# The softmax denominator as a 33rd value column, attention in two 64-column tiles, scores in blocks of three, small jobs in a PSUM bank of their own

**Profile.** The page is one execution under the profiler, slowest core; times in us unless marked ns, Lnnn a source line. Parts: engine busy times, 40 slices in busy tenths (PEclk is TensorE's granted clock), DMA queues, the critical chain, the costliest instruction groups (busy, mean ns, idle before and its releaser), DMA issues.

```text
span 1582.2 us, 22458 instructions
## 1 busy us (share of the span) xinstructions
PE 1408.2 (89%) x7648; PEld 507.9 (32%) x7648; DVE 967.2 (61%) x1146; ACT 836.1 (53%) x1121; POOL 202.8 (13%) x154
## 2 busy tenths in 40 slices
PE   4579999989899899999999899998989989898983
PEld 1223233323333233333333233332323333232331
DVE  4666675756657575664757666575666757575323
ACT  1025655555565555555556555555555555565652
POOL 3000020201111020110201011020111102011101
PEclk8679999999999998999999999999999999999997
DMA  5664636353553635355363545426364551531120
GB/s 163 131 138 117 119 107 133 93 133 86 122 113 116 127 93 132 86 121 114 98 137 90 139 88 121 113 86 139 83 154 83 125 118 61 110 81 45 47 68 14
DMA packets 108400, 167.82 MB, mean 106 GB/s; under 512 B 23904, under 2 KB 29808, under 8 KB 108160
## 3 DMA queue, kind: packets, MB, share of 16 engines
q1 hardware_dynamic: 79360, 114.41, 34.6%
q10 hardware_dynamic: 28928, 51.91, 10.0%
HBM read 105.39 MB, written 44.07 MB: 94 GB/s over the span
## 4 chain that ended last, share of the span: by engine, by line
PE 54%; DMA 11%; SPq 10%; DVE 9%; ACT 7%; issue 6%; ACTq 2%; POOL 0%; DVEq 0%; POOLq 0%
PE den L555 10%; PE att L545 10%; PE ring L515 8%; PE ring L456 7%; PE ring L501 7%; PE ring L449 6%; SPq L352 6%; PE ring L531 5%; DMA shift<-neg_max 4%; DVE row_max L917 4%; SPq L320 3%; ACT probs L600 3%; DMA parts_k<-split 3%; DVE x L960 1%; DMA q_stack<-shift 1%
## 5 line engine op out<-in xcount | busy, mean ns | idle before, releaser
L917 DVE TENSOR_REDUCE row_max<-ring 128x2 f32<-128x1024 f32 x512 | 619.3, 1221 | 182.3 <-PE ring L531 178.7
L600 ACT ACTIVATE probs<-ring 128x1024 f32<-128x1024 f32 x512 | 519.4, 1023 | 391.5 <-PE ring L515 382.6
L515 PE MATMUL ring<-q_stack,k_stack 51*128 51x512 f32 x1024 | 264.0, 512 | 71.4 <-DMA q_stack<-shift 39.2
L545 PE MATMUL att<-probs,values 128*32 128x512 f32 x2048 | 282.6, 625 | 2.3 <-ACT probs L600 1.8
L555 PE MATMUL den<-probs,pick 128*32 128x512 f32 x2048 | 284.4, 628 | 0.2 <-ACT den_rows L708 0.2
L531 PE MATMUL ring<-k_stack,q_stack 49*128 49x512 f32 x1024 | 224.3, 436 | 39.2 <-ACT probs L600 12.1
L515 PEld LDWEIGHTS ring<-q_stack,k_stack 51*128 51x128 f32 x1024 | 98.4, 188 | 443.7 <-issue 229.1
L531 PEld LDWEIGHTS ring<-k_stack,q_stack 49*128 49x128 f32 x1024 | 102.3, 197 | 73.9 <-ACT probs L600 24.5
L501 PE MATMUL ring<-probs2T,values 128*128 128x512 f32 x256 | 116.5, 598 | 3.5 <-issue 3.5
L794 POOL TENSOR_TENSOR xs<-xs,mask_b 128x512 f32<-128x512 f32 x32 | 40.2, 1278 | 592.3 <-ACT mask_b L719 592.3
L449 PE MATMUL ring<-xs,wq_sb 128*128 128x512 f32 x128 | 69.9, 676 | 16.7 <-DMA xs<-x_dram 8.5
(11 more groups left out here) (71 smaller groups left out, 1098.3 us busy)
## 6 DMA issues: line engine op xcount, KB each, us to landing
q_stack<-parts_q SPq DMA_DIRECT2D x192, 128.0 KB, 4.2
k_stack<-parts_k SPq DMA_DIRECT2D x192, 128.0 KB, 6.7
xs<-x_dram ACTq DMA_DIRECT2D x32, 512.0 KB, 3.8
parts_q<-split SPq DMA_DIRECT2D x32, 512.0 KB, 3.8
parts_k<-split SPq DMA_DIRECT2D x32, 512.0 KB, 3.6
ctx_v<-ctx_dram ACTq DMA_DIRECT2D x32, 512.0 KB, 3.5
ctx_k<-ctx_dram ACTq DMA_DIRECT2D x16, 512.0 KB, 5.0
mean<-raw SPq DMA_DIRECT2D x256, 32.0 KB, 2.0
```

The costliest lines, as they stand in the source:

```text
L515: last = nc.tensor.matmul(ps[:, a, :], k_stack[p][rows, PAIRS * g + pair, kb * P:kb * P + P], q_stack[p][rows, PAIRS * g + pair, :], start ...
L545: last = nc.tensor.matmul(att[32 * i:32 * i + 32, :], values[p][:, kb, head, :], probs[sub % 2][:, odd, i, :], start=(kb == 0), stop=(kb = ...
L600: nc.scalar.activation(probs[sub % 2][:, odd, 2 * pair:2 * pair + 2, :], slot("st", b, t), ACT.Exp, scale=SCALE).then_inc(exp_done.sem, 1)
L917: nc.vector.reduce_max(row_max[:, t // 16, :, t % 16], slot("mx", b + 1, t), axis=AX.X).then_inc(max_done.sem, 1)
```

**Old kernel.**

| | before |
|---|---|
| median of 3 runs | 1584.16 us (1583.45 to 1587.83) |
| profiled execution: time, span | 1584.07 us, 1582.2 us |
| TensorE (PE) busy | 1408.2 us, 89% |
| VectorE (DVE) busy | 967.2 us, 61% |
| ScalarE (ACT) busy | 836.1 us, 53% |
| GpSimd (POOL) busy | 202.8 us, 13% |
| attention products (L545) / denominators (L555), PE busy | 282.6 us / 284.4 us |
| score products (L515) / maxima products (L531), PE busy | 264.0 us / 224.3 us |

**Computes.**

```python
q, k, v = Wq @ x + bq, Wk @ ctx + bk, Wv @ ctx + bv       # 256 channels = 16 heads x 16
attn = softmax(q.T @ k / 4)                               # per head, 512 x 512
mean, ex2 = attn @ v, attn @ (v * v)
std = sqrt(relu(ex2 - mean * mean))
x1 = masked_instance_norm(x) * std + mean
q2, k2, v2 = W1q @ x1 + b1q, W1k @ ctx + b1k, W1v @ ctx + b1v   # q2, k2: 32 channels
out = softmax(q2.T @ k2) @ v2.T + x1
```

**Modification.** The values tile gets a 33rd column of ones, so that an attention product gives 16 means, 16 second moments and the denominator. Two heads are taken at once, in 64-column tiles at partitions 0 and 64; the separate denominator products are gone. The element now has 22 blocks: three jobs of the ring (scores, maxima, or one of the two large value projections), then one or two attention units of two heads, then at most one small job, which goes to a bank of its own, one at a time. Moments are copied out 8 times an element, not 4, and moved by 48 transfers, not 32; the four denominator transfers from a separate bank are gone. The value biases are added later (to the moments' result and to the output), the copies of values go from DVE to ACT, and `mean` and `ex2` have two buffers.

```diff
-        values = [sb(f"values{p}", [P, KB, HEADS, 2 * D], fp32) for p in range(2)]
-        probs = [sb(f"probs{p}", [P, 2, GROUP, T], fp32) for p in range(2)]
+        values = [sb(f"values{p}", [P, KB, HEADS, COLS], fp32) for p in range(2)]
+        probs = [sb(f"probs{p}", [P, KB, 2, T], fp32) for p in range(2)]
...
-        den = ctx.enter_context(nc.psum_tensor("den", [P, T], fp32))
+        spare = ctx.enter_context(nc.psum_tensor("spare", [P, T], fp32))
...
+            def claim_spare(b, kind, off, n):
+
+                before = job_before(SPARE_JOBS, SPARE_SEQUENCE, 1, b, kind, off, n)
+                if before is not None:
+                    k, d, m = before
+                    tally, per = FREED[k]
+                    pe.wait_ge(*tally.after(d, per * (m + 1)))
...
-            def denominators(d, sub, odd):
-
-                if sub == 0 and not odd:
-                    pe.wait_ge(*den_copied.after(d, 0))
-                for i in range(GROUP):
-                    last = nc.tensor.matmul(den[32 * i:32 * i + 32, :], pick[:, sub // 2, :], probs[sub % 2][:, odd, i, :],
-                                            start=(sub == 0 and not odd), stop=(sub == SUBS - 1 and odd == 1))
...
+            def attend(d, p, u):
+
+                h, kb = divmod(u, KB)
+                pe.wait_ge(*exp_done.after(d, u + 1))
                 if kb == 0:
-                    pe.wait_ge(*att_copied.after(d, g))
-                    if g == 0:
-                        pe.wait_ge(*v_squared.after(d, 2))
-                for i in range(GROUP):
-                    head = HALF * (i % 2) + PAIRS * g + i // 2
-                    last = nc.tensor.matmul(att[32 * i:32 * i + 32, :], values[p][:, kb, head, :],
-                                            probs[sub % 2][:, odd, i, :], start=(kb == 0), stop=(kb == KB - 1))
...
+                    pe.wait_ge(*att_copied.after(d, h))
+                    if h == 0:
+                        pe.wait_ge(*v_squared.after(d, 1))
+                for a in range(2):
+                    last = nc.tensor.matmul(att[STRIP * a:STRIP * a + COLS, :], values[p][:, kb, HALF * a + h, :],
+                                            probs[h % 2][:, kb, a, :], start=(kb == 0), stop=(kb == KB - 1))
+                last.then_inc(att_done.sem, 1)
...
+                for m in range(BLOCKS):
+                    for kind, off, n in BLOCK_JOBS[m]:
+                        if not exists(b + off):
+                            continue
+                        if kind == "st":
+                            scores(b, p, n)
+                        elif kind == "mx":
+                            maxima(b, 1 - p, n)
+                        else:
+                            big(b, kind, off, n)
+                    for off, u in ATTEND[m]:
+                        if exists(b + off):
+                            attend(b + off, (p + off) % 2, u)
+                    if m in FILLERS:
+                        kind, off, n = FILLERS[m]
                         if exists(b + off):
                             filler(b, kind, off, n)
```

More of the change, by code:

```diff
@@ L50 @@
 RING = 3
+BLOCKS = 22
+UNITS = (2, 2, 1, 1, 2, 2, 1, 2, 1, 1, 2, 1, 2, 1, 1, 2, 1, 1, 2, 1, 1, 2)
+assert len(UNITS) == BLOCKS and sum(UNITS) == STEPS
 AT = {
[3 rows of a table removed]
[L60 to L64, removed]
@@ L74 @@
[L74 to L77, removed]
[4 rows of a table added]
+    "load q": -52, "load k": -37, "load maskrow 0": -32, "load maskrow 1": -21, "load v": -11, "load x": 22,
+    "load ctx 1": 15, "mask": 24, "x sums 0": 28, "x sums 1": 29, "mean^2": 31, "sqrt": 33, "scale 0": 45,
+    "result": 53,
+    "v^2": -8, "mask x 0": 25, "mask x 1": 25, "mean 0": 30, "mean 1": 30, "var 0": 32, "var 1": 32,
+    "invert": 24, "ex2": 30, "stats": 30, "clamp": 33, "x scale": 34, "x shift": 35, "x mask": 35, "scale 1": 45,
@@ new lines @@
+    "store q": -46, "store k": -29, "stack 0": -28, "stack 1": -20, "shift 0": -6, "shift 1": 2, "pack den": 22,
+    "spread inv": 28,
+}
+BIG = {AT[_kind, 0] % BLOCKS: (_kind, -(AT[_kind, 0] // BLOCKS), 0) for _kind in ("v", "v2")}
+FILLERS = {_when % BLOCKS: (*_job[:1], -(_when // BLOCKS), _job[1]) for _job, _when in AT.items()
+           if isinstance(_job, tuple) and _job[0] not in ("v", "v2")}
+SCORES = [_job for _t in range(STEPS) for _job in (("st", 0, _t), ("mx", 1, _t))]
+BLOCK_JOBS, _next = [], 0
@@ L78 @@
+for _m in range(BLOCKS):
+    _jobs = [BIG[_m]] if _m in BIG else []
+    _count = RING - len(_jobs)
+    BLOCK_JOBS.append(_jobs + SCORES[_next:_next + _count])
+    _next += _count
+assert _next == len(SCORES)
+JOBS = [_job for _jobs in BLOCK_JOBS for _job in _jobs]
+SPARE_JOBS = [FILLERS[_m] for _m in range(BLOCKS) if _m in FILLERS]
+assert len(JOBS) % RING == 0 and len(SPARE_JOBS) == 18
 OFFSET = {(_kind, _n): _off for _kind, _off, _n in JOBS}
+_order = [(-1, STEPS - 2), (-1, STEPS - 1)] + [(0, _u) for _u in range(STEPS - 2)]
@@ L79 @@
+ATTEND = [_order[sum(UNITS[:_m]):sum(UNITS[:_m + 1])] for _m in range(BLOCKS)]
+PAIR_END = {_m: (-_off, _us // KB) for _m in range(BLOCKS) for _off, _us in ATTEND[_m] if _us % KB == KB - 1}
+assert len(PAIR_END) == HALF
 FIRST, LAST = -3, B + 1
@@ L111, in due, with in_order @@
 def due(b, t, when):
-    if t != when % STEPS:
+    if t != when % BLOCKS:
         return None
-    d = b - when // STEPS
+    d = b - when // BLOCKS
     return d if exists(d) else None
 def parity(p, when):
-    return (p + when // STEPS) % 2
-SEQUENCE = [(_kind, _b + _off, _n) for _b in range(FIRST, LAST + 1) for _kind, _off, _n in JOBS if 0 <= _b + _off < B]
+    return (p + when // BLOCKS) % 2
+def in_order(jobs):
+    return [(kind, b + off, n) for b in range(FIRST, LAST + 1) for kind, off, n in jobs if 0 <= b + off < B]
+SEQUENCE, SPARE_SEQUENCE = in_order(JOBS), in_order(SPARE_JOBS)
 _BEFORE_LOOP = sum(0 <= _b + _off < B for _b in range(FIRST, LOOP_FROM) for _, _off, _ in JOBS)
 PLACE = {_job: (_i - _BEFORE_LOOP) % RING for _i, _job in enumerate(SEQUENCE)}
-assert all(0 <= _b + _off < B for _b in range(LOOP_FROM - 1, LOOP_TO) for _, _off, _ in JOBS)
+assert all(0 <= _b + _off < B for _b in range(LOOP_FROM - 1, LOOP_TO) for _, _off, _ in JOBS + SPARE_JOBS)
 def ring_place(kind, d, n):
@@ L135, in ring_place, with job_before @@
     return JOBS.index((kind, OFFSET[kind, n], n)) % RING
-def ring_before(b, kind, off, n):
+def job_before(jobs, sequence, places, b, kind, off, n):
     if isinstance(b, int):
[L141 to L144, removed]
+        at = sequence.index((kind, b + off, n)) - places
+        return sequence[at] if at >= 0 else None
+    at = jobs.index((kind, off, n)) - places
+    k, o, m = jobs[at]
     return k, (b + o if at >= 0 else b - 1 + o), m
@@ L156, in build @@
                    for p in range(2)] for h in range(2)]
-    den_dram = nc.dram_tensor("den_dram", (HEADS, T), fp32, kind="Internal").ap()
+    den_dram = [nc.dram_tensor(f"den_dram{p}", (HEADS, T), fp32, kind="Internal").ap() for p in range(2)]
     inv_dram = nc.dram_tensor("inv_dram", (HEADS, T), fp32, kind="Internal").ap()
@@ L356, in pack_denominators, with compact @@
[L356 to L362, removed]
-                for i in range(GROUP):
[L364 to L367, removed]
+            def compact(d, p, j):
+                sp.wait_ge(*att_copied.after(d, j + 1))
+                if j == 0:
+                    sp.sem_inc(turns, 1)
+                    sp.wait_ge(*x_shifted.after(d - 1, 0))
+                    sp.sem_inc(turns, 1)
+                    sp.wait_ge(*den_in.after(d - 1, 0))
+                for a in range(2):
+                    for m, dst in enumerate((means[p], ex2s[p])):
+                        sp.dma_start(dst[D * j:D * j + D, a, :], raw[j % 2][STRIP * a + D * m:STRIP * a + D * m + D, :])\
+                            .then_inc(moments_in[j % 2].sem, 16)
+                    sp.dma_start(den_dram[p][HALF * a + j:HALF * a + j + 1, :],
+                                 raw[j % 2][STRIP * a + 2 * D:STRIP * a + COLS, :]).then_inc(moments_in[j % 2].sem, 16)
@@ L368, in pack_denominators @@
+            def pack_denominators(d, p):
+                for n in range(2):
+                    sp.wait_ge(*moments_in[n].after(d + 1, 0))
+                    sp.sem_inc(turns, 1)
                 sp.wait_ge(*inv_out.after(d, 0))
-                sp.dma_start(dens[:, :], den_dram.rearrange("h (c t) -> (h c) t", t=HEADS * T // P))\
+                sp.dma_start(dens[:, :], den_dram[p].rearrange("h (c t) -> (h c) t", t=HEADS * T // P))\
                     .then_inc(den_in.sem, 16)
@@ L387, in body @@
             def body(b, p):
-                for t in range(STEPS):
+                for m in range(BLOCKS):
+                    if m in PAIR_END:
+                        later, j = PAIR_END[m]
+                        if exists(b - later):
+                            compact(b - later, (p + later) % 2, j)
+                    when = AT["pack den"]
+                    d = due(b, m, when)
```

(131 more changed lines are left out.)

279 lines of the change are left out of this document (100 added, 179 removed), and 7 rows, old and new, of the table AT.

**Effect.** Run time went up by 1.4%.

The changed kernel takes 1607.38 us (median of 4 runs, 1604.98 to 1613.34) against 1585.99 us (median of 4) of the kernel before: the ratio is 1.0141, with a 95% interval of 1.0107 to 1.0175. It is 1.4% slower. The profiled execution has a span of 1604.4 us.

What follows compares the result with a forecast made beforehand. The prediction took TensorE to bound the kernel and summed 3 us (tile shapes), 3 (waits) and 1 (clock) to 7 us an element, 112 us over 16 elements off 1584: 1472 us, range 1415 to 1540.

Steps and rivals of the forecast that it cites:

- TensorE bounds the kernel: Whole kernel: TensorE busy 373.69 of 400 us from 600 to 1000 us, against 254.76 on VectorE and 225.17 on ScalarE.
- a round of two tiles would cost as much as one of four: Attention rounds on TensorE: a round stays near 1.00 us, so the missing denominators alone are worth almost nothing.
- Fewer changes of tile shape: TensorE's order of work: 22 blocks instead of 32 steps, 0.2 to 0.3 us for each of ten saved, about 3 us an element.
- the two old waits: TensorE's waits for VectorE's split (15.5 us in 800) and the shift rows (24.8): together 4.5 us an element to gain.
- Of that I take 3: TensorE's waits: 3 of the 4.5 us an element counted as gain, since the single small bank brings its own waits.
- the clock might come back to 1.0: TensorE's granted clock, 0.96 before, falls after waits; its return to 1.0 gives up to 3 us, 1 counted.
- The prediction's way to the other side: Single small bank: TensorE waits 1.5 us more at each of 18 small jobs, giving 1610 us; slower had chance 0.09.
- ScalarE's added work: ScalarE: value copies and four more moment copies, about 4 us an element, go into slack.
- the 7 us of the forecast: Summed gain per element; over 16 elements 112 us off 1584 us.

**Why the prediction was wrong.**

The prediction was 1472 us, faster by 7 us in each element; the kernel takes 1607 us, 1.4% more than before.

The main cause is one wait. After the change VectorE multiplies the second moments by the inverted denominators in block 8 of 22 of the next element, where the inverses haven't landed. Working in order, it holds back the maxima whose ring slot the second attention's value projection takes. TensorE waits for them 2.9 us an element on average (1.1 to 4.8) and then runs that projection in 5.7 us on average and not in 3.7, mostly at the lower level of its clock. With the multiplication one block later, nothing else, the kernel took 1543.3 us, 64 us less and 0.970 of the kernel before. With the multiplication in its place but reading the mask, which is there early, it took 1549.6 us, so it is the wait and not the work. Without this wait the change is a gain. With it the steady part gains nothing, and the longer end of the last element, 148 us from its first scores and not 132, makes most of the 22 us that are lost.

Point by point:

- That TensorE bounds the kernel was right, in both traces.
- That a round of two tiles would cost as much as one of four, so that the missing denominators alone bring nothing, was right: 0.98 us against 1.00, and there are 32 rounds in both.
- Fewer changes of tile shape were to bring about 3 us an element. The saving came, and more: rounds gave 2.4 us and scores and maxima 2.1. That the changes of shape are its reason is not shown: no run varied them alone. The Trainium skill, in "TensorEngine Tiling (Array Packing)", section Tiling Modes, says that changing the tiling mode drains TensorE. The trace agrees so far as a double round takes 1.84 us where two single ones take 1.96; the drain itself is not seen.
- That the two old waits, for the shift rows and for VectorE's split, would go was right: neither is in the list of waits after.
- "Of that I take 3, since the single small bank brings waits of its own" is the step that failed. It set the waits to come as a small discount on the waits removed, and looked for them at the small bank. TensorE's waits were to fall by 3 us an element and rose by 2.0 (6.2 to 8.2), and the projection slowed by the new wait added 2.0 more. In the 800 us from 600 to 1400 none of the waits is at the bank: 53.4 us are waits for VectorE's maxima, and 17.9 are pauses where the loop's body begins again (the loop's edge). With the multiplication one block later 30.4 of the 53.4 remain; what holds those was not tried.
- The prediction checked the place of a job against the arrival of what it needs for the shift rows alone. The rows to check it for the inverses were in the trace of the kernel before, where GpSimd starts on the inverses when they land:

```profile
714.17 0.51 PE L515 MATMUL ring<-q_stack,k_stack 51*128 51x512 f32 x2 [2.93 <-DMA q_stack<-shift]
...
750.75 2.53 POOL L801 TENSOR_TENSOR mean<-mean,probs 128x512 f32<-128x512 f32 x2 [20.89 <-DMA probs<-inv_dram]
...
756.35 1.28 DVE L935 TENSOR_TENSOR ex<-ex,probs 128x512 f32<-128x512 f32 x2
```

Before, an element's inverses were there 36.6 us after the next element's first scores (714.17 to 750.75), and VectorE came to them after 42.2 (756.35). In the changed kernel, in an element away from the loop's edge, the same first scores and VectorE's multiplication are these:

```profile
811.15 0.50 PE L501 MATMUL ring<-q_stack,k_stack 51*128 51x512 f32 x2
...
845.81 2.38 DVE L890 TENSOR_TENSOR ex<-ex,probs 128x512 f32<-128x512 f32 x2 [2.31 <-DMA probs<-inv_dram]
```

Here the inverses land after 34.7 us, no later than before, but VectorE asks after 32.4 (845.81 less the wait of 2.31). In one at the loop's edge it asks after 36.5 us (715.06 to 751.53) and gets them after 40.2 (755.23). So it is VectorE's request that moved, some 6 to 10 us ahead; only at the loop's edge do the inverses come later too, after 38.6 to 40.4 us in its four elements, against 33.8 to 35.7 in the other seven.

- That the clock might come back to 1.0, counted as 1 us an element, failed with it: it is 0.95 from 600 to 1000 us. The lower level lies in six stretches there, each of 7 to 15 us: four around the second attention's value projection (granted clock 0.62 to 0.76) and two at the loop's pauses (0.64 and 0.66). The rest is at 0.98 to 1.00. With the multiplication one block later, four banks at the end and no loop, it was 1.00.
- The loop was not in the prediction. Written out without it, the changed kernel took 1578.6 us (29 us less) and the kernel before 1571.1 us (15 us less). So the change made an old cost larger. Why a pass costs it more wasn't found. The queue that carries instructions moved 35 transfers from 600 to 1400 us in the changed kernel and 25 without its loop, three passes; for the kernel before it was 40 and 33. That the added transfers are the reason is not shown. That before the same place had the wait for the shift rows, which covered part of it, fits the fall of that wait from 24.8 to 18.4 us without the loop, but is argued and not shown.
- The drain, the end of the last elements with nothing else left to do, was left out. With one bank for the small jobs, the second attention is a chain there: each block of its scores goes through TensorE, VectorE and ScalarE before the next. With four banks at the end the kernel took 1592.1 us, 15 us less.
- The prediction's way to the other side, a chain through ScalarE and VectorE at the single bank in all 16 elements, gave 1610 us. That this is near the measured 1607 is luck. In the steady part no such wait is found, and its price doesn't add up: 1.5 us at each of 18 small jobs is 27 us an element, 432 us in all, which makes some 1900 us.
- ScalarE's added work went into slack, as said: 234.5 us busy of 400 after, 225.2 before.

With the multiplication one block later, four banks at the end and no loop the kernel took 1493.5 us, and an element 85.7 us and not 92.8. That this is the 7 us of the forecast is luck in part, since the loop is out of only one of the two. With the loop in both and the wait gone, an element takes 88.0 us against 92.8; with the loop in neither, 85.7 against 91.6: 4.8 and 5.9 us. So the table without the new wait gains most of what was forecast. What failed is that the gain was taken for the table as it was written.

**What to carry to other kernels.**

When a table of steps is rewritten, list for every in-order engine what each step waits for, and work out from the trace before how long after the element's start that thing lands and is asked for. A step that asks some microseconds too early on an engine off the critical path holds back everything behind it; here a single number in the table was worth 4%. Count the drain and the loop's edge apart from the steady part: the resource reduced to one brought no wait here where other work stood in between, and its full chain where none did.

**What the runs showed of the hardware.**

- A wait of TensorE cost more than its length. In eleven elements the waits ahead of the second attention's value projection were 32 us, 2.9 an element, and the stretch after the longer ones, at a granted clock of 0.62 in one of them, made a projection of 3.7 us into one of 5.7 on average; moving the wait off brought 5.3 us an element, 1.8 times its length.
- A back edge of a loop cost the changed kernel 7 to 8 us (four of them, 29 us by the run without a loop): two pauses, 5.2 to 6.4 us together, with nothing waited for that the trace shows, and the lower clock after them. The Trainium skill, in "Runtime: NRT & Kernel Launch", section Instruction fetch mechanics, says that a taken branch breaks the sequential prefetch, and that execution stalls for a fetch where the target isn't in the pages at hand. The trace agrees that the pauses come with the branch: without the loop they fell from 17.9 to 0.9 us in 800. At one edge the instruction queue moved four transfers from 708 to 724 us, none in the 24 us before and one in the 28 us behind. That TensorE stands still for these transfers is not shown.
- A round of two 64-column tiles with 33 columns took 0.98 us, a round of four 32-column tiles 1.00: no cost of the 33rd column can be seen. Two such tiles without it were not run.
